# Linear attention in a fused block: score blocks of half a tile on the diagonal only, three running states a sequence, and a new order of the engines

### What is the reference?

```
h = layernorm(x)
q = elu(h Wq^T + bq) + 1;  k = elu(h Wk^T + bk) + 1;  v = h Wv^T + bv     # 16 heads of 8
# by chunks of 128 tokens, S and z carried along the sequence:
num = tril(q k^T) v + q S
den = sum(q * (cumsum(k) + z))
S  += k^T v ;  z += sum(k)
x  = x + layernorm((num / den) Wo^T + bo)
y  = layernorm(x) * gamma + beta
f  = silu(y W1 + b1) W2 + b2               # W1, W2 dequantised from integers, 128x512 and 512x128
x  = x + layernorm(layernorm(x) + 0.5 * f) # the inner residual is the normalised x
```

### What does the change do?

A chunk is now half a tile, 64 tokens. Of the scores only the diagonal 64x64 blocks are made, two a head and tile, so that 4 blocks a quad of heads and tile stand where 6 stood (`BLOCKS`), and the mask covers 1024 columns. Three states a sequence, after 64, 128 and 192 tokens, serve the later chunks. For them all four tiles of k are transposed and copied, and v is laid out by token once more (`v_tok`), since `vpad` is gone. Each projection of v is now written out by four copies to `vtwo` and two to `v_tok`, where two went to `vtwo` and one to `vpad`. The masking of the states covers 768 columns in one instruction, where two of 128 stood. The order of the work is new on all four engines, in the steps and in the fill: among other things, TensorE transposes x before the first numerators of a step and projects k and v right after them, x is normalised one group further ahead on GpSimd's side, and the set-up of rows and weights goes through other banks.

```diff
-BLOCKS = 2 + JH
+BLOCKS = 4
+CHUNKS = 3
...
-        vpad = [sb(f"vpad{i}", [P, JH * STEP]) for i in range(2)]
-        vtwo = sb("vtwo", [P, 2, 2 * STEP + 2 * DH])
-        ktok = sb("ktok", [P, 2, D])
-        state = [sb(f"state{i}", [P, 2, D]) for i in range(2)]
+        vtwo = sb("vtwo", [P, 2, 2, 2 * STEP + 2 * DH])
+        v_tok = sb("v_tok", [P, 2, GT])
+        ktok = sb("ktok", [P, TILES, D])
+        state = [sb(f"state{i}", [P, 2 * CHUNKS, D]) for i in range(2)]
...
+        def xT_bank(G):
+            return (bank_b, bank_o, bank_a)[G][:] if G < 3 else bank_b[:]
+
...
+        def state_part(G):
+
+            cut = bank_o[:, 0:2 * CHUNKS * JH * DH] if G == 0 else bank_b[:, 2 * D:2 * D + 2 * CHUNKS * JH * DH]
+            return cut.rearrange("p (b f) -> p b f", b=2)
...
+                for h in range(2):
+                    tokens = slice(h * HP, (h + 1) * HP)
+                    nc.scalar.activation(stagger(vtwo[0:HP, G % 2, h, :], 0, 2), src[tokens, 0:2, :, :], ACT.Copy)
+                    nc.scalar.activation(stagger(vtwo[HP:P, G % 2, h, :], 2, 2), src[tokens, 2:4, :, :], ACT.Copy)
+
...
+            def vtok_out(G):
+                once(act, state_in_psum, G - 1)
+                nc.scalar.activation(v_tok[0:HP, 0, :], bank_b[0:HP, :], ACT.Copy)
+                nc.scalar.activation(v_tok[:, 1, :].rearrange("p (b s f) -> p b s f", b=2, s=2)[:, :, 0, :],
+                                     bank_b[:].rearrange("p (b s f) -> p b s f", b=2, s=2)[:, :, 0, :],
+                                     ACT.Copy).then_inc(v_ready, 1)
...
-                nc.scalar.activation(ktok[:].rearrange("p b f -> p (b f)"), bank_a[:, 0:2 * D],
+                nc.scalar.activation(ktok[:].rearrange("p c f -> p (c f)"), (bank_o if G == 0 else bank_a)[:],
...
                     normalise_x(n + 1)
+                    xT_out(n + 1)
                     rdT_out(n)
-                xT_out(n + 1)
+                k_out(n + 1)
+                v_out(n + 1)
+                normalise_t(n - 1)
+                q_out(n + 1)
+                hT_out(n - 1)
+                vtok_out(n + 1)
                 if n == 1:
                     rdT_out(n)
-                k_out(n + 1)
-                normalise_t(n - 1)
-                q_out(n + 1)
-                v_out(n + 1)
-                hT_out(n - 1)
-                for j in range(2 if n == 1 else 1):
-                    qm_out(n + 1, j, 0)
+                qm_out(n + 1, 0, 0)
...
-                    stats_a(n - 1)
                     mask_scores(n, 1)
                     first_residual(n - 1)
+                    phi_k(n + 1)
                     second_residual(n - 2)
-                mask_scores(n, 2)
-                phi_k(n + 1)
-                cumulate_k(n + 1)
+                    mask_scores(n, 2)
+                    cumulate_k(n + 1)
+                else:
+                    mask_scores(n, 2)
+                    phi_k(n + 1)
+                    cumulate_k(n + 1)
                 phi_q(n + 1)
                 mask_scores(n, 3)
-                spread_q(n + 1, 2 if n == 1 else 1, 0)
...
-                    last = nc.vector.tensor_tensor(state[G % 2][:, b, :].rearrange("p (g f) -> p g f", g=QUADS),
-                                                   state_part(G, b)[:, None, :].to_broadcast([P, QUADS, JH * DH]),
-                                                   blockdiag[:].rearrange("p (g f) -> p g f", g=QUADS), ALU.mult)
-                last.then_inc(state_ready, 1)
+                quads = [P, 2 * CHUNKS, QUADS, JH * DH]
+                nc.vector.tensor_tensor(state[G % 2][:].rearrange("p m (g f) -> p m g f", g=QUADS),
+                                        state_part(G).rearrange("p b (m f) -> p (b m) f", m=CHUNKS)[:, :, None, :].to_broadcast(quads),
+                                        blockdiag[:].rearrange("p (g f) -> p g f", g=QUADS)[:, None, :, :].to_broadcast(quads),
+                                        ALU.mult).then_inc(state_ready, 1)
...
-                for b in range(2):
-                    last = nc.tensor.transpose(bank_a[:, tile(b)], kT[G % 2][:, tile(2 * b)], ident[:])
+                for c in range(TILES):
+                    last = nc.tensor.transpose((bank_o if G == 0 else bank_a)[:, tile(c)], kT[G % 2][:, tile(c)], ident[:])
                 last.then_inc(ktok_in_psum, 1)
...
-                        last = nc.tensor.matmul(state_part(G, b)[quad, :], ktok[:, b, quad],
-                                                stagger(vpad[G % 2][:], 0, JH)[:, :, 2 * QUADS * b + g, :],
-                                                start=True, stop=True)
+                        values = slice(2 * b * P + JH * DH * g, 2 * b * P + JH * DH * (g + 1))
+                        nc.tensor.matmul(state_part(G)[quad, b, 0:2 * JH * DH], ktok[:, 2 * b, quad],
+                                         v_tok[:, :, values], start=True, stop=True, skip_group_check=True)
+                    for g in range(QUADS):
+                        quad = slice(JH * DH * g, JH * DH * (g + 1))
+                        values = slice(2 * b * P + JH * DH * g, 2 * b * P + JH * DH * (g + 1))
+                        nc.tensor.matmul(state_part(G)[quad, b, 2 * JH * DH:], ktok[:, 2 * b, quad],
+                                         v_tok[:, 1, values], start=True, stop=False, skip_group_check=True)
+                    for g in range(QUADS):
+                        quad = slice(JH * DH * g, JH * DH * (g + 1))
+                        values = slice((2 * b + 1) * P + JH * DH * g, (2 * b + 1) * P + JH * DH * (g + 1))
+                        last = nc.tensor.matmul(state_part(G)[quad, b, 2 * JH * DH:], ktok[:, 2 * b + 1, quad],
+                                                v_tok[:, 0, values], start=False, stop=True, skip_group_check=True)
                 last.then_inc(state_in_psum, 1)
...
-                for h in range(2):
-                    for g in range(QUADS):
-                        rows = slice(32 * g, 32 * g + 32)
-                        nc.tensor.matmul(banks[h * HP:(h + 1) * HP, g, 0:2 * HP], kT[G % 2][rows, c * P:c * P + HP],
-                                         qm[G % 2][rows, c, 2 * h:2 * h + 2, 0:HP], start=True, stop=True,
-                                         tile_position=(32 * g, h * HP))
-                for h in range(2):
-                    for g in range(QUADS):
-                        rows = slice(32 * g, 32 * g + 32)
-                        last = nc.tensor.matmul(banks[h * HP:(h + 1) * HP, g, 2 * HP:BLOCKS * HP],
-                                                kT[G % 2][rows, c * P + h * HP:c * P + (h + 1) * HP],
-                                                qm[G % 2][rows, c, :, HP:P], start=True, stop=True,
-                                                tile_position=(32 * g, h * HP))
+                for half in range(2):
+                    queries = slice(half * HP, (half + 1) * HP)
+                    for h in range(2):
+                        for g in range(QUADS):
+                            rows = slice(32 * g, 32 * g + 32)
+                            last = nc.tensor.matmul(banks[h * HP:(h + 1) * HP, g, half * P:(half + 1) * P],
+                                                    kT[G % 2][rows, c * P + half * HP:c * P + (half + 1) * HP],
+                                                    qm[G % 2][rows, c, 2 * h:2 * h + 2, queries], start=True, stop=True,
+                                                    tile_position=(32 * g, h * HP))
                 last.then_inc(scores_in_psum, 1)
 
             def numerators(G, c):
...
-                after_state = c % 2 == 1
-                if after_state:
-                    pe.wait_ge(state_ready, G + 1)
-                    for g in range(QUADS):
-                        nc.tensor.matmul(bank_o[32 * g:32 * g + 32, tile(c)], state[G % 2][:, c // 2, 32 * g:32 * g + 32],
-                                         qT[G % 2][:, tile(c)], start=True, stop=False, skip_group_check=True)
-                pe.wait_ge(sm_ready, 4 * G + c + 1)
-                for i in range(2):
-                    for g in range(QUADS):
-                        nc.tensor.matmul(bank_o[32 * g:32 * g + 32, c * P:c * P + HP], slot(vtwo[:, G % 2, :], i, c, g),
-                                         sm[c % 2][:, g, i, :], start=i == 0 and not after_state, stop=i == 1,
-                                         skip_group_check=True)
-                for j in range(JH):
-                    for g in range(QUADS):
-                        last = nc.tensor.matmul(bank_o[32 * g:32 * g + 32, c * P + HP:(c + 1) * P],
-                                                slot(vpad[G % 2][:], j, c, g), sm[c % 2][:, g, 2 + j, :],
-                                                start=j == 0 and not after_state, stop=j == JH - 1,
-                                                skip_group_check=True)
+                for half in range(2):
```

(85 more changed lines are left out.)

85 lines of the change are left out of this document (39 added, 46 removed).

### Where does the old version spend its time?

The page is one execution under the profiler, slowest core; times in us unless marked ns, Lnnn a source line. Parts: engine busy times, 40 slices in busy tenths (PEclk is TensorE's granted clock), DMA queues, the critical chain, the costliest instruction groups (busy, mean ns, idle before and its releaser), DMA issues.

```text
span 196.3 us, 8568 instructions
## 1 busy us (share of the span) xinstructions
PE 178.6 (91%) x3609; PEld 124.0 (63%) x3609; DVE 159.3 (81%) x386; ACT 126.5 (64%) x301; POOL 118.7 (60%) x214
## 2 busy tenths in 40 slices
PE   5767979889999999999999999999999998998990
PEld 4533647556487737965686648774796567865980
DVE  6589599989798888888888989888888869868214
ACT  3775662869682996479764985599647971335661
POOL 4590605237553298467875589449856685596872
PEclk9997999999999999999999999999999999999997
DMA  4793000000000000100010001000010002000103
GB/s 121 216 269 90 3 3 5 5 3 3 3 5 3 0 3 5 57 3 0 5 57 3 3 0 58 3 3 3 0 58 5 3 0 62 3 3 0 53 0 107
DMA packets 8075, 6.04 MB, mean 31 GB/s; under 512 B 347, under 2 KB 7014, under 8 KB 8038
## 3 DMA queue, kind: packets, MB, share of 16 engines
q1 hardware_dynamic: 8016, 5.51, 9.4%
q10 hardware_dynamic: 22, 0.01, 0.0%
HBM read 3.41 MB, written 2.10 MB: 28 GB/s over the span
## 4 chain that ended last, share of the span: by engine, by line
PE 61%; ACT 14%; DVE 10%; issue 8%; POOL 2%; DMA 2%; POOLq 0%; DVEq 0%; ACTq 0%
PE bank_a L1148 13%; PE bank_a L1136 7%; PE bank_b L1136 7%; PE bank_s L1062 5%; PE bank_c L955 4%; PE bank_s L1056 4%; PE bank_o L1090 4%; DVE sm L741 4%; PE bank_c L1105 3%; ACT z L581 3%; PE bank_o L1085 2%; ACT q_exp L539 2%; ACT hT L587 2%; ACT k_lin L534 2%; PE bank_s L1000 2%
## 5 line engine op out<-in xcount | busy, mean ns | idle before, releaser
L741 DVE TENSOR_TENSOR sm<-bank_s,causal 128x1536 f32<-128x1536 f32 x32 | 55.9, 1746 | 4.0 <-PE bank_s L1062 3.8
L1148 PE MATMUL bank_a<-w2c,act_h 128*128 128x128 f32 x224 | 28.6, 281 | 0.8 <-ACT act_h L595 0.8
L1148 PEld LDWEIGHTS bank_a<-w2c,act_h 128*128 128x128 f32 x224 | 26.1, 191 | 4.8 <-issue 2.7
L431 POOL TENSOR_TENSOR qkcum<-qT,kcum 128x512 f32<-128x512 f32 x8 | 10.3, 1281 | 25.8 <-issue 13.0
L1062 PE MATMUL bank_s<-qm,kT 32*64 32x256 f32 x512 | 21.1, 378 | 0.0
L1090 PE MATMUL bank_o<-sm,vpad 128*32 128x64 f32 x1024 | 20.4, 219 | 0.3 <-issue 0.3
L418 POOL TENSOR_SCALAR tr<-t,r_t,nb_t 128x128 f32<-128x128 f32 x32 | 17.3, 551 | 0.4 <-POOL nb_t L411 0.2
L1056 PE MATMUL bank_s<-qm,kT 32*64 32x128 f32 x512 | 14.8, 286 | 2.5 <-DVE kT L749 1.9
L1090 PEld LDWEIGHTS bank_o<-sm,vpad 128*32 128x32 f32 x1024 | 16.8, 110 | 0.4 <-issue 0.4
L595 ACT ACTIVATE act_h<-bank_b,b1c 128x512 f32<-128x512 f32 (+1 forms) x16 | 10.5, 658 | 9.8 <-PE bank_b L1136 9.8
L1136 PE MATMUL bank_a<-hT,w1c 128*128 128x512 f32 x28 | 15.6, 637 | 1.3 <-ACT hT L587 1.1
(11 more groups left out here) (154 smaller groups left out, 432.4 us busy)
## 6 DMA issues: line engine op xcount, KB each, us to landing
y<-o_sb SPq DMA_DIRECT2D x7, 256.0 KB, 2.3
x_all<-L_attn_x SPq DMA_DIRECT2D x3, 256.0 KB, 3.1
q_sb<-L_ffn_fc_q SPq DMA_DIRECT2D x2, 256.0 KB, 4.5
s_row<-L_ffn_fc_scales SPq DMA_DIRECT2D x2, 256.0 KB, 7.0
y<-o_sb SPq DMA_DIRECT2D x2, 128.0 KB, 1.9
w_raw<-L_attn_Wk SPq DMA_DIRECT2D x1, 64.0 KB, 2.4
w_raw<-L_attn_Wq SPq DMA_DIRECT2D x1, 64.0 KB, 2.3
w_raw<-L_attn_Wv SPq DMA_DIRECT2D x1, 64.0 KB, 2.3
```

The lines of the kernel that those rows point to most:

```text
L431: nc.gpsimd.tensor_tensor(qkcum[:], qT[G % 2][:], kcum[:], ALU.mult).then_inc(qkcum_ready, 1)
L741: nc.vector.tensor_tensor(sm[c % 2][:].rearrange("p g b q -> p g (b q)"), bank_s[:].rearrange("p (g j) q -> p g (j q)", g=QUADS)[:, :, 0:B ...
L1148: last = nc.tensor.matmul(fc2_bank(U)[:, tile(c)], act_h[:, i, tile(c)], w2c[:, i, :], start=i == 0, stop=i == FB - 1)
```

### How long did it take before?

| what | value |
|---|---|
| time, median of 3 runs | 197.37 us |
| the profiled execution | 198.01 us |
| its span in the trace | 196.3 us |
| TensorE matmul busy | 178.6 us (91%) |
| VectorE busy | 159.3 us (81%) |
| ScalarE busy | 126.5 us (64%) |
| GpSimd busy | 118.7 us (60%) |
| mean granted TensorE clock | 0.986 |

### Faster or slower?

Faster: a run takes 3.8% less time than it did.

The changed kernel takes 189.64 us (median of 4 runs, 189.49 to 191.25), against 197.38 us for the kernel before, measured beside it. The ratio is 0.962, with a 95% interval of 0.957 to 0.967: 7.7 us or 3.8% less.

The account below looks back on a forecast made before the run. The prediction took TensorE to bound a steady step and VectorE only the fill. From 197.4 us it took 8 us for seven groups and 2 us for the fill, predicting 187.5 us, range 184.5 to 192 us.

Parts of the forecast that it names:

- 8 us saved in the steps: Steady steps: about 1.2 us saved in each of the seven groups behind the first, 8 us in all.
- 2 us in the fill: Fill: four score maskings on the chain go from 1746 ns to about 1.2 us each, giving 2 us.
- A steady step, forecast to lose 1.2 us: TensorE, each group: 1.0 us net from products, about 1.2 us with the pause filled by the new order.
- the pause before the feed-forward: TensorE, steady step: the one pause shown, 0.21 us before the feed-forward's first product, is filled by the new order.
- The scores were to lose 0.30 us a tile: TensorE scores: two sets of eight 128-column products make 0.54 us a tile, 0.30 less, 1.2 us a group.
- Numerators: TensorE numerators: a first tile saves about 0.1 us, a second about 0.2; 0.6 us a group.
- Transposes of k: TensorE, each group: two more transposes cost 0.3 us, half of the 0.59 us that four took.
- the products of the states: TensorE, each group: sixteen more small products for the states cost about 0.48 us.
- For seven groups: Steps: all seven groups behind the first gain the step's saving of about 1.2 us, 8 us in all.
- VectorE bounds only the fill: VectorE bounds only the fill, where masking holds 6.9 us of 56 us; TensorE bounds a steady step.
- The order was taken for a small item: New order: about 0.2 us a group from the filled pause; in the fill it may give or take a microsecond.
- the way to lose: ScalarE: extra v copies between hT and first SiLU, TensorE waiting some 1.5 us in six steps, about 199 us; slower 0.06.

### Why was the prediction right, and where it was not?

The forecast was 187.5 us (184.5 to 192), from 8 us saved in the steps and 2 us in the fill. The changed kernel takes 189.64 us, 7.7 us less than before, so direction and range held. Several of its terms did not.

**The main cause.** TensorE's stream of products sets the steady step, within half a microsecond, and the change makes that stream 1.3 us shorter: 0.81 us because products were taken out, and 0.49 us because those left as they were follow one another sooner in the new order, where large ones stand side by side. The saving shows in the time only because ScalarE's work was put in another order too. The steady step fell from 21.34 to 20.17 us, five steps or 5.86 us of the 8.5 us that the span lost. The kernel before with the new order of the steps, and all its products and masks, had a step of 20.99 us and took 0.5% less time. The new chunks with the old order in the steps had one of 21.91 us, and the kernel took 198.78 us, 0.4% more than the kernel before. Neither part gives the gain, and together they give 3.8%.

**A steady step, forecast to lose 1.2 us: right in sum (1.17 us), partly by luck.** The forecast had 1.0 us from the products and 0.2 from the pause before the feed-forward. The scores were to lose 0.30 us a tile and lost 0.21 on average (0.85 a step), since 16 products of 128 columns take 0.62 us and not twice the 0.27 us that the first eight seemed to take. Numerators lost 0.59 us a group, as forecast. Transposes of k cost 0.28 us more (0.3 forecast), and the products of the states 0.35 us more (0.48 forecast). Those parts net 0.81 us. The pauses did not shrink but grew: the pause of 0.29 us went, and 0.42 us of others came. What filled the gap was a term that the forecast did not have. All the other products, whose work is the same in both kernels, take 13.55 us of a step before, read from start to start, and 13.06 us in the new order (read where score products had been added, as no wait falls between them there). In the old order a step changes eight times from products on the whole 128x128 array to products on parts of it and back, in the new one five times, and each end of such a run goes with some 0.1 us. The 16 products of the feed-forward's second layer take 1.98 us with small products on both sides and 1.89 us with small ones on one side only; the projection of k takes 1.06 and 0.96 us. With the order alone changed, both fall in the same way.

**"For seven groups": this term failed.** Only five steps paid. The first step became longer, from 20.02 to 20.84 us. There TensorE waits in the changed kernel, for 1.29 us before the second half of the first numerators and for 0.67 us for a masking. The wait of 1.29 us has no releaser in the profile ("issue"). It has the same length in four other kernels with the new chunks, whatever was changed in them, and is all but gone in the one with score products added, whose first step took 20.15 us in spite of 1.1 us more of products. So more or less work on the engines does not explain it. The last group, with the tail, saved 0.31 us. So the groups behind the first gave 5.4 us, not 8. What this wait is was not taken apart by a run and stays open.

**The fill, forecast at 2 us, gave 3.15 us.** With the smaller mask alone in the kernel before, 1.49 us came until group 0, where the forecast had 2 us for four maskings. The remaining 1.7 us come from the rest of the change there, the new order among it; no run split them. So the total came out within the range in part by luck: a fill that gave more made up for some of what the steps gave less.

**"VectorE bounds only the fill": true of the kernel before, not of the changed one.** In the old order a smaller mask moved the steady step by nothing (21.34 us both times). In the new one, a second VectorE instruction that gave each masking its 0.54 us back took the step from 20.17 to 20.60 us and the span from 187.8 to 192.8 us.

**The order was taken for a small item, and it wasn't.** The forecast gave it 0.2 us a step, the pause it fills. That is near what it is worth to the old products (0.35 us). With the new chunks it carries the result, because ScalarE now writes v out of the accumulator memory by four copies of 0.38 us and two more. In the old order the four stand behind q and in front of hT, the transposed input of the feed-forward's first product. Moving the four copies back there in the changed kernel, and nothing else, took the steady step from 20.17 to 21.26 us and the span from 187.8 to 193.0 us: TensorE waited 0.54 us for z (the normalised input, not yet transposed) and 0.41 us for hT in a step. In the changed kernel they run while ScalarE would wait for the scale of z. The forecast had named ScalarE's copies of v as the way to lose, at 199 us by a wait of 1.5 us in each step. The new chunks in the old order took 198.8 us, with waits of 1.04 and 0.48 us in a step. The place was not the one named: the forecast had the copies between hT and the first SiLU, and the longer wait is for hT itself, behind the copies.

**What holds the changed kernel's step now.** The products alone fill 19.75 us of the 20.17. This was found by adding 1.12 us of score products to a step, which then took 20.87 us without these waits. The other 0.42 us is waiting. Part of it is a closed chain through GpSimd, which is busy for only 62% of the span: q's product with the sums of k, the residual, the output, the scale r_a of the attention's norm, the sum t, its scale r_t, z and q again, each right behind the one before. When the two small instructions for r_a were put ahead of the scaling of the next x, which nothing is in a hurry for, the steady step fell from 20.17 to 19.99 us and the ratio to before from 0.962 to 0.953. The other 0.24 us is the wait of q's projection for a bank that VectorE still reads. The Trainium skill ("Perfetto Trace Analysis", section "Identifying the Most-Contended Engine") says to optimise the engine with the highest occupancy first, and to judge TensorE by other measures than its busy time. In these traces an engine of 62% set part of the step, because its work lies in a closed chain. The same page's "Optimization Strategy", to look for the gaps of the engine and for what blocks them, leads there: TensorE's gap of 0.19 us in front of the transposed z ends with z, z waits for r_t, and r_t, through t, for r_a.

### What carries over to other kernels?

When products are taken off a bound engine, count what the change adds on the engines that feed it, and place that work where its engine would wait anyway: here the same chunks came with 3.8% less time in one order of the steps and with 0.4% more in another. Keep products on the whole array side by side, since each end of a run of them went with some 0.1 us here. In a software pipeline add up each loop that comes back to itself one step later, not only each engine's busy time; here a loop without slack set part of the step, and an engine at 62% lay on it. Count a saving per step only for the steps whose trace shows the bound, and read the first and the last one by themselves.

### What did the runs show of the hardware?

Eight score products of 128 columns, on 32 rows each, take 0.27 us as the first set of a tile, as the start of the next set shows. A second set of the same kind adds 0.35 us and a third 0.30 (0.62 us for two sets, 0.92 us for three). The first set's start-to-start time is therefore too small a price for a product in a longer row of them.

A run of products on the whole 128x128 array took longer where products on parts of it stood at its ends. From start to start, 16 products of the feed-forward's second layer took 1.98 us with small products on both sides and 1.88 to 1.89 us on one side; the projection of k took 1.06 us and 0.96 us; that of v 0.98 us with small products behind it and 0.89 us with none on either side. No run changed the neighbours alone, so the cause of the 0.1 us is not shown, only that it went with them in every steady step that was read.

The granted TensorE clock was 1.00 in the steady steps of both kernels (2.4 GHz), so no part of the difference there comes from it. From the end of the steady steps on it was 0.97 before and 0.99 after, so part of the 0.31 us that this stretch saved may be the clock's.
